# The first convolution tiled by region, with the convolution stages one step apart over 49 steps

## The diff under test

The first convolution is tiled by region: 49 tiles of 32 images x 16 x 16 pixels for each half of the batch, in place of 56 chunks of four images x the width. A single loop of steps runs, in each step s, the first convolution of region s, the depthwise convolution of region s-1 and the pointwise one of region s-2; the strided convolution stands at steps 7gy+6 and 7gy+9. G holds two regions, D's regrouping always goes to DQ, X holds two rows of the image, and the image loads are spread over the steps. The depthwise matrices are made for one region at a time. ScalarE issues the residual's four moves for each region in its own queue; each partition's piece of a region is one run of 1536 values (6144 bytes), where a run was 384 values (1536 bytes).

```diff
-            for gy in range(GRID):
-                for c in range(CHUNKS):
-                    first_conv(gy, c)
-                    if c == 0 and gy:
-                        second_conv(gy - 1)
-                    if c == 1 and gy:
-                        third_conv(gy - 1)
-                depthwise(gy, 0)
-                depthwise(gy, 1)
-                for g in range(GRID):
-                    if g + 2 < GRID:
-                        depthwise(gy, g + 2)
-                    pointwise(gy, g)
-                strided_conv(gy, 0)
-                strided_conv(gy, 1)
+            for step in range(LAST_STEP + 1):
+                if step < REGIONS:
+                    first_conv(step)
+                if step >= 10 and step % GRID == 3:
+                    second_conv(step // GRID - 1)
+                if step >= 11 and step % GRID == 4:
+                    third_conv(step // GRID - 1)
+                if 1 <= step <= REGIONS:
+                    depthwise(step - 1)
+                if step >= 2:
+                    pointwise(step - 2)
+                for gy, k in strided_at(step):
+                    strided_conv(gy, k)
...
+            def first_conv(r):
+                base = BANKS["c0", r]
+                pe.wait_ge(x_split, r + 1)
+                if r < 3:
+                    wait(pe, c0_act, 3 * r)
+                if strided_at(r - 1):
+                    pe.wait_ge(pw_add, 3 * (r - 2))
                 else:
-                    pe.wait_ge(c0_act, gy * (3 * CHUNKS) + 3 * (c - 1))
-                pe.wait_ge(x_split, gy * CHUNKS + c + 1)
+                    wait(pe, dw_act, 3 * (r - 1))
...
+            def depthwise(r):
+                base = BANKS["dw", r]
                 pe.wait_ge(wd_ok, r + 1)
...
+                pe.wait_ge(c0_act, 3 * (r + 1))
...
+                wait(pe, pw_add, 3 * (r - 1) if r == REGIONS - 1 or not strided_at(r) else 0)
...
+            def pointwise(r):
+                base = BANKS["pw", r]
                 pe.wait_ge(wp_ok, r + 1)
...
+                pe.wait_ge(c0_act, 3 * min(r + 3, REGIONS))
...
+                pe.wait_ge(dq[r % 2], 64 * (r // 2 + 1))
...
+            for step in range(REGIONS + 1):
+                gy, g = step // GRID, step % GRID
+                if step < REGIONS:
+                    if gy < GRID - 1 and g < 6:
+                        if g == 0:
+                            sp.wait_ge(x_split, GRID * gy + 1)
+                            sp.wait_ge(x_cleared, 2)
+                        image_rows(gy + 1, g // CIN, g % CIN)
+                if step >= 1:
+                    r = step - 1
+                    sp.wait_ge(dw_act, 3 * (r + 1))
+                    wait(sp, pw_mm, 3 * (r - 1))
                     for q in range(4):
-                        sp.dma_start(dst[32 * q:32 * q + 32, :],
-                                     D[q:P:4, g % 2, :, :].rearrange("p t n -> p (t n)")).then_inc(dq[g % 2], 16)
...
+                        sp.dma_start(DQ[32 * q:32 * q + 32, r % 2, :],
+                                     D[r % 2][q:P:4, :, :].rearrange("p t n -> p (t n)")).then_inc(dq[r % 2], 16)
...
+            def move_residual(r):
+                gy, g = r // GRID, r % GRID
+                act.wait_ge(c0_act, 3 * (r + 1))
+                if gy and g < GRID - 1:
+                    act.wait_ge(c1_mm, 2 * (gy - 1) + (1 if g + 1 < GROUPS[0][1] else 2))
+                for q in range(4):
+                    act.dma_start(GQ[32 * q:32 * q + 32, g + 1, :],
+                                  G[q:P:4, r % 2, :, :, :].rearrange("p b t x -> p (b t x)")).then_inc(gx[r % 2], 16)
+
+            for step in range(LAST_STEP + 1):
+                if step < REGIONS:
+                    first_gelu(step)
+                if step >= 10 and step % GRID == 3:
+                    second_gelu(step // GRID - 1)
+                if 1 <= step <= REGIONS:
+                    depthwise_gelu(step - 1)
+                if step < REGIONS:
+                    move_residual(step)
+                if step >= 2:
+                    last_gelu(step - 2)
+                for gy, k in strided_at(step):
+                    strided_gelu(gy, k)
```

More of the change, by code:

```diff
@@ L39 @@
 GW = RS + 2
-BC = 4
-CHUNKS = HALF // BC
+LAST_STEP = REGIONS + 1
 NREG = HALF * RS
@@ L46, with strided_at, bank_sets @@
 NP = GRID * CH * GRID
+GROUPS = ((0, 4), (4, 7))
+def strided_at(step):
+    found = [(gy, 0) for gy in range(GRID) if step == GRID * gy + 6]
+    return found + [(gy, 1) for gy in range(GRID) if step == min(GRID * gy + 9, LAST_STEP)]
+def bank_sets():
+    order = []
+    for step in range(LAST_STEP + 1):
+        if step < REGIONS:
+            order.append(("c0", step))
+        if 1 <= step <= REGIONS:
+            order.append(("dw", step - 1))
+        if step >= 2:
+            order.append(("pw", step - 2))
+        order += [("c1", x) for x in strided_at(step)]
+    return {job: 3 * (n % 2) for n, job in enumerate(order)}
 O_DW, O_BDW, O_PW, O_BPW = 0, 441, 490, 1078
@@ L62, in conv_phase @@
         space = Y1[:, :, :].rearrange("p j d -> p (j d)")
-        X = sb("X", [KS, HALF, XW])
-        XS = sb("XS", [KS, 2, 2, BC, XW], F32R)
+        X = sb("X", [KS, 2, HALF, XW])
+        XS = sb("XS", [KS, 2, 2, HALF, HALO], F32R)
         XR = (slice(0, KX), slice(KLO, KS))
-        G = sb("G", [P, GRID, HALF, 3, RS])
+        G = sb("G", [P, 2, HALF, 3, RS])
         GQ = sb("GQ", [P, GRID + 1, 3 * NREG])
-        DQ = sb("DQ", [P, 2, 3, NREG])
-        D = space[:, 0:3072].rearrange("p (s t n) -> p s t n", s=2, t=3)
+        DQ = sb("DQ", [P, 2, 3 * NREG])
+        D0 = sb("D0", [P, 3, NREG])
+        D = (D0, space[:, 4480:6016].rearrange("p (t n) -> p t n", t=3))
         H1 = space[:, 0:3584].rearrange("p (q b x) -> p q b x", q=4, b=HALF)
         H2 = space[:, 3584:4480].rearrange("p (h b x) -> p h b x", h=2, b=HALF)
-        WD = space[:, 3584:4160].rearrange("p (s t x n) -> p s t x n", s=2, t=3, x=3)
-        AC = space[:, 4480:5488].rearrange("p (k g t y) -> p k g t y", k=3, g=GRID, t=3)
-        ACt = space[:, 5488:5824].rearrange("p (g t y) -> p g t y", g=GRID, t=3)
+        WD = sb("WD", [P, 2, 3, 3, 32])
+        MD = sb("MD", [P, 3, 3, 3, RS])
         W0 = sb("W0", [KS, 2, 3, P], F32R)
@@ L85, in conv_phase @@
         W3 = sb("W3", [P, 2, 2, 96])
-        TAB = sb("TAB", [P, 2, O_PW])
-        TABR = sb("TABR", [P, REGIONS])
+        TAB = sb("TAB", [P, 3, O_BDW])
+        TBD = sb("TBD", [P, 3, REGIONS])
         TQ = sb("TQ", [P, 3, NP])
         TQB = sb("TQB", [P, 2, REGIONS])
-        BD = sb("BDW", [P, 3, GRID])
-        BP = sb("BPW", [P, 2, GRID])
         mY = sb("mY", [P, 3, HALO])
@@ L130, in conv_phase @@
         SCALED = 46
-        COPIED = SCALED + 1 + 15 + 2 + 2 + 4 + 4
+        COPIED = SCALED + 1 + 15 + 2 + 2 + 4 + 7
         TRANSPOSED = COPIED + 6
@@ L134, in conv_phase @@
         HALVES = ((0, NP // 2), (NP // 2, NP))
-        GROUPS = ((0, 4), (4, 7))
-        C1_BANKS = ((0, 1, 2, 7), (3, 4, 5, 6))
+        BANKS = bank_sets()
         x_cleared = sem("x_cleared")
@@ L157, in conv_phase @@
         g3 = sem("g3")
-        gx_pairs = sem("gx_pairs")
-        gx_last = tuple(sem(f"gx_last{i}") for i in range(3))
+        gx = (sem("gx_even"), sem("gx_odd"))
         dq = (sem("dq_even"), sem("dq_odd"))
@@ L175, in wait, with strided_banks @@
                 eng.wait_ge(s, n)
[L177 to L199, removed]
+        def strided_banks(gy, k):
+            base = BANKS["c1", (gy, k)]
+            return (base, base + 1, base + 2, 6 if base else 7)
         def residual(g, t):
@@ L206, in _, with image_rows @@
         def _(sp):
-            def rows(gy):
+            def image_rows(gy, h, c):
                 first, last = gy == 0, gy == GRID - 1
[L209 to L225, removed]
@@ L245, in _ @@
-            sp.wait_ge(wd_ok, REGIONS)
+                src = x[h * HALF:(h + 1) * HALF, c]
+                p = KLO * h + c * HALO
+                dst = X[:, gy % 2, :, 1:1 + SIDE]
+                sp.dma_start(dst[p + 1:p + 1 + RS], src[:, RS * gy:RS * gy + RS, :].rearrange("b y x -> y b x")).then_inc(x_loaded, 16)
+                if not first:
+                    sp.dma_start(dst[p:p + 1], src[:, RS * gy - 1:RS * gy, :].rearrange("b y x -> y b x")).then_inc(x_loaded, 16)
+                if not last:
+                    sp.dma_start(dst[p + HALO - 1:p + HALO],
+                                 src[:, RS * gy + RS:RS * gy + RS + 1, :].rearrange("b y x -> y b x")).then_inc(x_loaded, 16)
+                else:
+                    sp.dma_start(dst[p + HALO - 1:p + HALO],
+                                 zrow[0:1, :].unsqueeze(1).broadcast_to([1, HALF, SIDE])).then_inc(x_loaded, 16)
@@ new lines, in _ @@
+            sp.wait_ge(x_cleared, 1)
+            for h in range(2):
+                for c in range(CIN):
+                    image_rows(0, h, c)
+            for step in range(REGIONS + 1):
[10 more added lines that the diff above has]
```

(184 more changed lines are left out.)

96 lines of the change are left out of this document (4 added, 92 removed).

## The program it belongs to

```python
def region_layer_dw(x, wdw, sdw, bdw, wpw, spw, bpw):
    B, C, H, W = x.shape
    h, w = (H // G, W // G)                                   # G = 7, h = w = 16
    xr = x.reshape(B, C, G, h, G, w).transpose(0, 2, 4, 1, 3, 5).reshape(B, G * G * C, h, w)
    y = gelu(bn(conv(xr, wdw, 1, 1, groups=G * G * C), sdw, bdw))
    y = bn(conv(y, wpw, 1, 0, groups=G * G), spw, bpw)
    xr = y + xr
    return xr.reshape(B, G, G, C, h, w).transpose(0, 3, 1, 4, 2, 5).reshape(B, C, H, W)
x = gelu(bn(conv(x, w0, 1, 1), s0, b0))                       # 3 -> 12 channels, 3 x 3
x = region_layer_dw(x, wdw, sdw, bdw, wpw, spw, bpw)
x = gelu(x)
x = gelu(bn(conv(x, w1, 4, 0), s1, b1))                       # 12 -> 48, 4 x 4, stride 4
x = gelu(bn(conv(x, w2, 2, 0), s2, b2))
x = bn(conv(x, w3, 2, 0), s3, b3)                             # 192 features for each of 49 tokens
```

## Baseline

| what | value |
| --- | --- |
| time, median of 3 runs (lowest to highest) | 2657.49 us (2656.01 to 2667.07) |
| the profiled execution: its time, its span | 2654.91 us, 2653.1 us |
| 130 to 860 us, inside the tower: TensorE busy | 622.0 of 730 us |
| the same stretch: DMA share | 0.81 to 0.85 |
| 1000 to 2653 us, after the tower: TensorE busy | 1534.5 of 1653 us |
| mean granted TensorE clock | 0.948 of full speed |

### Profiler output for the unedited kernel

How to read it: one execution, slowest core, us unless ns; L and a number is a source line. 1 busy time by engine, 2 the same in 40 slices (tenths; PEclk the granted TensorE clock), 3 DMA queues, 4 the chain that set the end, 5 groups by cost and what they waited for, 6 DMA issues and landing times.

```text
span 2653.1 us, 54243 instructions
## 1 busy us (share of the span) xinstructions
PE 2347.1 (88%) x20576; PEld 1613.0 (61%) x20576; DVE 1289.9 (49%) x3080; ACT 1153.3 (43%) x1722; POOL 134.7 (5%) x240
## 2 busy tenths in 40 slices
PE   2888979888897884279999999999999999999999
PEld 1655546454554444157777777777777777777776
DVE  5342423424233135455555555555555555555554
ACT  0354453535445230244454544445454454544444
POOL 3000000000000000200000000000000000000000
PEclk9998989999899895589999999999999999999999
DMA  5869797887978000300000000000000000000000
GB/s 27 120 88 134 85 139 91 114 118 90 141 89 124 1 0 0 105 1 2 3 1 2 1 1 2 1 2 1 2 1 1 2 1 2 1 1 2 1 2 3
DMA packets 85974, 99.87 MB, mean 38 GB/s; under 512 B 45425, under 2 KB 78226, under 8 KB 85855
## 3 DMA queue, kind: packets, MB, share of 16 engines
q1 hardware_dynamic: 54872, 68.96, 17.5%
q10 hardware_dynamic: 30985, 29.22, 9.7%
HBM read 18.58 MB, written 2.41 MB: 8 GB/s over the span
## 4 chain that ended last, share of the span: by engine, by line
PE 48%; ACT 6%; issue 2%; DVE 1%; SPq 0%; DMA 0%; ACTq 0%; POOL 0%; POOLq 0%; DVEq 0%
PE psf L1457 12%; PE psf L1447 11%; PE psf L1490 9%; PE psf L1471 7%; PE psf L1482 3%; PE psf L1463 2%; ACT L1546 1%; ACT L1541 1%; ACT C L1538 1%; PE psf L1487 1%; PE psf L1496 1%; ACT HF L1546 1%; PE psf L1499 1%; DVE ZT L1642 1%; SPq L1357 0%
## 5 line engine op out<-in xcount | busy, mean ns | idle before, releaser
L1546 ACT ACTIVATE HF<-psf 128x768 f32<-128x768 f32 x512 | 387.1, 808 | 258.8 <-PE psf L1447 258.4
L1457 PE MATMUL psf<-HF,CT 128*64 128x384 f32 x2048 | 386.8, 499 | 0.6 <-DVE YT L1612 0.6
L1447 PE MATMUL psf<-R,FD 64*128 64x384 f32 x3072 | 339.8, 352 | 7.9 <-ACT HF L1546 7.9
L1490 PE MATMUL psf<-FW,YT 128*128 128x384 f32 (+1 forms) x1280 | 292.9, 358 | 1.8 <-DVE LT L1628 1.8
L1490 PEld LDWEIGHTS psf<-FW,YT 128*128 128x128 f32 (+1 forms) x1280 | 211.7, 189 | 135.1 <-issue 133.1
L1471 PE MATMUL psf<-FW,ZT 128*128 128x192 f32 x1536 | 291.9, 325 | 0.7 <-DVE ZT L1642 0.7
L1447 PEld LDWEIGHTS psf<-R,FD 64*128 64x128 f32 x3072 | 256.9, 185 | 53.1 <-issue 37.2
L1471 PEld LDWEIGHTS psf<-FW,ZT 128*128 128x128 f32 x1536 | 259.2, 189 | 2.7 <-issue 1.8
L1639 DVE COPY ZS<-psf 128x384 f32<-128x384 f32 x256 | 142.6, 557 | 238.6 <-PE psf L1457 237.2
L1603 DVE TENSOR_TENSOR R<-psf,R 128x384 fp32r<-128x384 f32 x256 | 142.8, 558 | 236.1 <-ACT R L1532 236.1
L1532 ACT ACTIVATE R<-psf 128x384 fp32r<-128x384 f32 x256 | 125.7, 491 | 296.2 <-PE psf L1490 296.2
(11 more groups left out here) (254 smaller groups left out, 2710.1 us busy)
## 6 DMA issues: line engine op xcount, KB each, us to landing
GQ<-G ACTq DMA_DIRECT2D x84, 336.0 KB, 9.2
G<-Y SPq DMA_DIRECT2D x140, 192.0 KB, 6.8
DQ<-Y SPq DMA_DIRECT2D x56, 192.0 KB, 7.6
X<-in_x SPq DMA_DIRECT2D x42, 224.0 KB, 8.8
GQ<-G SPq DMA_DIRECT2D x28, 192.0 KB
GQ<-G SPq DMA_DIRECT2D x28, 96.0 KB
out_tokens<-fo SPq DMA_DIRECT2D x64, 36.8 KB
FW<-in_fw SPq DMA_DIRECT2D x1, 2304.0 KB, 14.2
```

Of the source, the lines that this page charges most:

```text
L1447: ins = mm(ps[:, HB + 2 * c + img, 0:HH], D[IMG[img], e % 2, pd, P * c:P * c + P], R[IMG[img], e % 2, pr, cols], start=(n == 0), stop=(n = ...
L1457: ins = mm(ps[IMG[img], ZB, 0:HH], CT[:, i // 2 % 2, c, IMG[img]], HF[:, 2 * (i % 2) + c, img, :], start=(c == 0), stop=(c == 1))
L1490: ins = mm(b[:, 0:HH], YT[0:rows, s, py, :], W1[0:rows, pw, HH * i:HH * i + HH], start=(n == 0), stop=(n == 4))
L1546: act.activation(HF[:, 2 * (i % 2) + c, :, :], ps[:, HB + 2 * c:HB + 2 * c + 2, 0:HH], ACT.Gelu_apprx_tanh).then_inc(h_act, 1)
```

## Forecast, written ahead of the run

TensorE was taken as nearest its limit in the tower, yet idle for about 104 of 730 us; some 80 us back, after D waits and pipeline filling and draining, gave likeliest 2575 us, range 2535 to 2630.

## Timing with the edit

The kernel now needs 0.8% less time.

The changed kernel takes 2636.31 us (median of 5 runs, 2629.76 to 2636.61) against 2656.53 us before (5 runs): a ratio of 0.992, 95% interval 0.990 to 0.994. It is 20 us faster, where 82 us were forecast and 2630 us was the slow end of the range. In the profiled executions all of it lies in the tower: from the first convolution's first matmul to the end of the third convolution's last it took 812 us before (65.7 to 878.0) and 793 us after (67.0 to 860.4).

The account below looks back on a forecast made before the run.

Parts of the forecast that it names:

- The sign: Whole kernel: faster was given a chance of 0.83, same 0.08, slower 0.09.
- Depthwise waits: Tower, second half of a row: TensorE idled 4.15 us before a depthwise; a first convolution was to follow every depthwise.
- ScalarE and VectorE had room: Tower: the two engines, busy 52 and 37 of 110 us, were expected not to limit.
- The two moves: Tower steps: D's move and the residual's, same size, start in the same moment and might share the DMA engines.
- The landing of 9.5 us: Tower steps: supposed time for D's move to land if both moves share the engines, against 6.8 us before.
- a wait of 0.5 us a step: Tower: each step waits half the excess, some 0.5 us, or 25 us over 49 steps.
- gelus (2 us) and landing alone: Between depthwise and its pointwise: about 2 us evictions plus 6.8 us landing, 8.8 us, just covered by 10.5 us.
- The forecast's own row: Profile row cited for the tower before the change: DMA already busy for a share of 0.82.
- The longer runs: Residual's move in the tower: longer runs should relieve the busy DMA; no size given.
- The first convolution: TensorE in the tower: 4.8 us estimated for 512 columns, from 2.13 and 2.14 us for 448.
- The sum: Tower: of about 104 us lost by TensorE, some 80 back, allowing for the wait and pipeline filling and draining.
- strongest way to the other side: Tower: residual's and image moves delay D to 16 us; steps wait over 3 us, 150 us lost, about 2700 us.

## Review

### Why the prediction was wrong

**The main cause of the outcome.** The change took away the waits before the depthwise convolutions (44.5 us in the tower before, 2.8 us after) and lengthened the waits for D's regrouping before the pointwise ones (48.0 us before, 71.1 us after). In the new order each step holds one regrouping of D and one of the residual, 0.79 MB each, and the full DMA engines take longer for the two than TensorE needs for a plain step (first, depthwise and pointwise convolution and nothing else). At 131 to 137 GB/s with a share above 1.0 the 1.57 MB take 11.5 to 12 us; a plain step in which TensorE does not wait is 10.64 us. With the residual's moves left out in 42 of 49 regions the waits for D fell from 71 to 21 us, D landed in 5.2 us instead of 9.2, the tower became 83 us shorter and the kernel took 2556 us.

**What was right.** The sign: 2636 us after 2657, though the gain is a quarter of the forecast's. Depthwise waits were to vanish, and did. ScalarE and VectorE had room. The two moves were said to share the engines, and they did. The landing of 9.5 us was set without working; that the median came to 9.2 (3.5 to 14.2 us in all) was luck.

**The step that failed** is the one that made of this landing a wait of 0.5 us a step, 25 us in all. Measured were 71 us, 1.45 us a step on average, in 30 waits of up to 7 us. Two things were missing. First, a landing is counted from each move's own issue, and the four issues of D follow one another over 2.5 us; the sum had gelus (2 us) and landing alone. Gelus, issues and landing are up to 13.6 us against 10.6 us of cover. The forecast's rule that a step waits half the excess would make 1.5 us of that, near the measured mean, but the half was given without a reason and no run tests it. Second, and more to the point, the move was treated as a latency that a step must cover, while it was an amount that a step must carry. The forecast's own row had it: 104 GB/s at a DMA share of 0.82 is 127 GB/s when full, and 1.57 MB at that rate are 12.4 us, more than the 10.5 us that were set for the step. That division was not made. Even one move fills the engines: without the residual's moves, D's ran alone from 432 to 437 us at 155 GB/s and a share of 0.98.

**The longer runs** of the residual (6144 bytes for 1536) were to relieve the DMA. The queue with the residual alone went from 8.3 to 6.6 us of engine time for a MB (28.91 MB in 29.5% of 810 us; 38.55 MB in 32.2% of 790 us). All queues together, the engines' time in the tower only fell from 662 to 644 us (81.7% of 810 us, 81.5% of 790 us).

**The first convolution** was put at 4.8 us for 512 columns by scaling 448; in most regions it takes 5.03 us, some 11 us more over 49 regions. With the columns read in one run it took 4.63 us, so the short runs of the tile by region cost about 20 us of TensorE's time. In the kernel's time this was not shown (median 2634.7 us, scattered over 20 us).

**The half clock behind a wait** was not in the sum. Thirteen of the pointwise convolutions that had waited took 4.1 to 5.3 us instead of 2.78, about 25 us together; where the windows resolve it, the granted clock there is 0.50. The kernel before has such stretched ones too, and the mean granted clock in the tower is nearly the same (0.94 before, 0.95 after), so a difference between the two kernels is not shown in it; but it is why a wait costs more than its length.

**Moment or amount.** With all bytes kept and the residual's moves issued some 4 us later in the step, the tower was 24 us shorter and the kernel took 2612.4 us; issued a step later, behind the next region's first gelu, it took 2611.6 us. In both D landed in 6.4 to 6.5 us and 51 to 52 us of waits stayed. So the moment of issue is worth about 24 us, and at these two later moments the rest stayed, which leaving out the bytes removed. A row of seven regions holds 12.6 MB of the two regroupings and the image, by the sizes of the issues; at 131 to 137 GB/s that is 92 to 96 us, an estimate, and without the residual's moves TensorE took about 95 us for a row. So DMA time that stands idle in a row can hardly be made up within it. The image loads are the smaller part: without them the tower was 15.6 us shorter, and with the residual late as well the tower was only 2.9 us and the median time 10 us less than with the residual late alone. Why they count so little then was not settled; they stand behind D in D's own queue, and without them it was the residual that landed earlier (8.1 us for 9.2).

**The sum.** TensorE's idle time in the tower fell from 120 to 90 us, by 30 us where about 80 were forecast, and its busy time grew from 692 to 703 us; together that is the 19 us by which the tower became shorter in the profiled executions. Of the 50 us that are missing in the idle time, 46 are the longer waits for D (71 us for 25). The growth of the busy time was not in the forecast: 49 first convolutions of 5.03 us take 15 us more than 56 of 4.14 us did. The forecast's strongest way to the other side, images and residual delaying D to 16 us, was the right place with too large a number.

### What to carry to other kernels

When stages are interleaved, write down the bytes that each step moves and divide them by the rate that the trace shows at a full DMA share; if that exceeds the compute of a step, reordering turns one wait into another. What helped here was fewer bytes, and in part a later issue of the move that nobody was waiting for. Around a strided convolution the DMA stood idle for some 6 to 8 us (277 to 283 and 323 to 331 us) while plain steps waited; buffers that let moves run on into these longer steps might use that time, but more than the two slots of D and G were not tried. Count a transfer that is issued in pieces from the issue of its first piece to the landing of its last.

### What the runs showed of the hardware

Moves between partitions of on-chip memory, with runs of 6144 bytes and two at a time, ran at 130 to 137 GB/s with all 16 engines busy. The Trainium skill, "DMA: Bandwidth & Descriptors", section "Where 436 GB/s comes from", puts the ceiling for such moves at 435 GB/s; by it the two regroupings of a step would take 3.6 us, an estimate. The measured rate is under a third of that, and it decides.

A second issuing engine brought no second set of DMA engines: D landed in 5.2 us alone and in 9.2 us with the residual in the other queue. The Trainium skill says so on the same page, "Issuing engines are not separate DMA queues": transfers started by different engines run on the same 16 and interleave. The trace agrees.

TensorE read 512 moving columns in 32 runs of 16 elements 9% slower than in one run (5.03 and 4.63 us, medians, for the 27 matmuls of a region).
